# State mixer: f32 gates without bf16 parts, and one weighing in every second group moved from GpSimd to VectorE

**Profile.** One profiled execution on the slowest core, in us unless ns is written; L12 is line 12 of the kernel. 1 busy time (PEld: TensorE's weight loads), 2 busy tenths in 40 slices (PEclk: granted clock), 3 DMA queues, 4 the chain that ended last, 5 costly groups with the idle time before them and its releaser, 6 DMA issues.

```text
span 2014.0 us, 29799 instructions
## 1 busy us (share of the span) xinstructions
PE 1684.7 (84%) x8672; PEld 1114.5 (55%) x8672; DVE 1536.4 (76%) x2139; ACT 1373.5 (68%) x3420; POOL 1203.1 (60%) x788
## 2 busy tenths in 40 slices
PE   5089886777777871998899997999998899988999
PEld 4067742444444560677433335999544334337999
DVE  6123379899999880233799997999888999988887
ACT  2322197788888724222899996888547899978885
POOL 4735504999999847353499991000698799970000
PEclk9599999899999975998899999999999999999999
DMA  9123392887777512233244543553661444534553
GB/s 295 53 79 103 135 123 92 260 261 258 246 253 260 181 52 71 85 102 126 99 168 171 208 167 132 185 187 126 162 172 53 157 172 175 205 146 160 183 185 102
DMA packets 148803, 319.77 MB, mean 159 GB/s; under 512 B 15104, under 2 KB 86563, under 8 KB 140369
## 3 DMA queue, kind: packets, MB, share of 16 engines
q1 hardware_dynamic: 140498, 302.05, 46.2%
q0 software_dynamic: 8192, 16.30, 2.4%
HBM read 213.35 MB, written 105.51 MB: 158 GB/s over the span
## 4 chain that ended last, share of the span: by engine, by line
PE 37%; DVE 25%; POOL 12%; issue 11%; ACT 9%; DMA 5%; DVEq 1%; SPq 0%; POOLq 0%; PEldq 0%; ACTq 0%; PEld 0%
PE ps L2279 11%; DVE arena L1652 6%; PE ps L1957 6%; PE ps L1970 6%; DVE arena L1658 5%; DVE arena L1650 5%; PE ps L2253 5%; POOL slot_inputs L618 4%; DMA arena<-state_gates 3%; ACT stage L966 2%; POOL arena L697 2%; POOL arena L665 2%; PE ps L2101 2%; PE ps L2419 1%; DVE XN L1551 1%
## 5 line engine op out<-in xcount | busy, mean ns | idle before, releaser
L2197 PE MATMUL ps<-arena 128*128 128x512 f32 x512 | 250.8, 613 | 13.6 <-POOL arena L697 13.4
L705 POOL TENSOR_TENSOR arena<-arena 128x864 f32<-128x864 f32 x128 | 210.1, 1642 | 75.0 <-DVE arena L1650 71.4
L2188 PE MATMUL ps<-c_phiT,arena 128*128 128x512 f32 x512 | 243.9, 601 | 6.0 <-DVE arena L1652 5.5
L697 POOL TENSOR_TENSOR arena<-arena 128x1024 f32<-128x1024 f32 x128 | 246.6, 1928 | 0.0
L2279 PE MATMUL ps<-arena 128*128 128x128 f32 x2048 | 243.2, 279 | 0.0
L2279 PEld LDWEIGHTS ps<-arena 128*128 128x128 f32 x2048 | 238.3, 195 | 1.0 <-issue 1.0
L630 POOL DMA_INDIRECT token_outputs<-arena x128 | 124.3, 971 | 141.9 <-DVE arena L1480 108.0
L1039 ACT ACTIVATE arena<-arena 128x32 f32<-128x32 f32 x640 | 195.8, 311 | 0.0
L1588 DVE TENSOR_TENSOR_SCAN arena<-ps,arena 128x1024 f32<-128x1024 f32 x84 | 189.4, 2275 | 6.0 <-ACT ps L940 2.0
L726 POOL COPY arena<-arena 128x512 f32<-128x512 f32 x16 | 21.2, 1327 | 283.1 <-PE ps L2241 283.1
L2197 PEld LDWEIGHTS ps<-arena 128*128 128x128 f32 x512 | 88.1, 190 | 164.2 <-issue 96.0
(11 more groups left out here) (248 smaller groups left out, 3842.3 us busy)
## 6 DMA issues: line engine op xcount, KB each, us to landing
arena<-state_gates SPq DMA_DIRECT2D x128, 512.0 KB, 5.0
logit_rows<-arena SPq DMA_DIRECT2D x128, 512.0 KB, 2.6
arena<-logit_rows SPq DMA_DIRECT2D x32, 1024.0 KB, 4.8
XN<-logit_rows SPq DMA_DIRECT2D x32, 1024.0 KB, 4.8
XT<-state_gates SPq DMA_DIRECT2D x40, 512.0 KB, 4.2
arena<-value_rows SPq DMA_DIRECT2D x32, 512.0 KB, 5.4
arena<-slot_inputs SPq DMA_DIRECT2D x32, 258.0 KB, 2.9
arena<-in_L_ffn_w SPq DMA_DIRECT2D x32, 256.0 KB, 3.8
```

The source lines that it names most:

```text
L697: pool.tensor_tensor(Dd[:, r, :].rearrange("p (n q) -> p n q", q=PSLOT), Ed[:, r, :].rearrange("p (n q) -> p n q", q=PSLOT), over(rD[:, r, ...
L705: pool.tensor_tensor(Ed[:, r, PSLOT * NA:].rearrange("p (n q) -> p n q", q=PSLOT), Lc[:, r, PSLOT * NA:].rearrange("p (n q) -> p n q", q=P ...
L2188: ins = pe.matmul(pbank(2 * h + c), xts[:, r // 2, :], phiT[:, at:at + CHUNK], start=True, stop=True)
L2197: ins = pe.matmul(pbank(4 + 2 * h + c), xns[:, r // 2, :], Dd[:, r, CHUNK * c:CHUNK * (c + 1)], start=start, stop=stop, skip_group_check=True)
```

**Timings so far.**

| | before |
|---|---|
| median of 3 runs | 2016.6 us (2012.93 to 2019.25) |
| profiled execution: time, span | 2015.87 us, 2014.0 us |
| busy over the span: TensorE, VectorE, ScalarE, GpSimd | 1684.7, 1536.4, 1373.5, 1203.1 us |
| loop over states, 350 to 690 us: TensorE, VectorE, ScalarE, GpSimd | 257.29, 316.96, 277.51, 331.54 of 340 us |
| projections ahead of it, 272 to 332 us: the same | 49.58, 54.26, 48.10, 2.49 of 60 us |

**Task.**

```python
proj = uc @ W_xproj                      # uc: 256 channels
dt, Bm, Cm = jnp.split(proj, [DT_RANK, DT_RANK + D_STATE], axis=-1)   # 8, 16 and 16 wide
delta = jax.nn.softplus(dt @ W_dt + b_dt)
dA = jnp.exp(delta[..., None] * A)
dBu = delta[..., None] * Bm[:, :, None, :] * uc[..., None]
def step(h, inp):
    dA_t, dBu_t, C_t = inp
    h = dA_t * h + dBu_t
    y = jnp.einsum('bdn,bn->bd', h, C_t)
    return (h, y)
y = ys.transpose(1, 0, 2) + uc * D
```

**Modification.** C is no longer split into bf16 parts: the projection gives B, C and the step sizes once, in f32, and `split_bc` goes. The columns of C that ScalarE uses come from 32 f32 transposes, issued behind the second step-size product, instead of 32 bf16 matmuls behind the last. The spread uses f32 rows of C, four of them loaded from DRAM for each sequence into one of two buffers. Of two groups (32 states) GpSimd weighs 9 instead of 10 and VectorE 7 instead of 6. Transposing, weighing and adding back are signalled in halves of 512 columns.

```diff
-POOL_STATES, DVE_STATES = (1, 5, 7, 11, 15), (3, 9, 13)
+POOL_STATES, DVE_STATES = (1, 5, 7, 11, 15, 17, 21, 27, 31), (3, 9, 13, 19, 23, 25, 29)
+GATE_ROWS = sorted({n % DS for n in DVE_STATES})
...
+            def gate_rows(b):
+                for i, n in enumerate(GATE_ROWS):
+                    sp_.dma_start(C_rows[i:i + 1, b % 2, :], bvals[DS + n:DS + n + 1, TIME * b:TIME * (b + 1)]).then_inc(sem("C_rows%d" % (b % 2)), 16)
+
             sp_.wait_ge(sem("x_ps"), CHUNKS)
+            sp_.wait_ge(sem("bc"), 1)
             for g in range(SCANS):
                 b, d, n = unit(g)
+                if g in (NB, 2 * NB):
+                    gate_rows(g // NB - 1)
+                if d == 0 and n == 8 and 1 <= b < BATCH - 1:
+                    sp_.wait_ge(sem("bc"), 1 + DVE_TERMS // BATCH * b)
+                    gate_rows(b + 1)
...
-                act.activation(BCs[0:96, ds(b * TIME + CHUNK * h, CHUNK)], pbank(6 + h)[0:96, :], ACT.Copy).then_inc(sem("dts"), 1)
...
             def weigh_turned(g):
                 b, d, n = unit(g)
-                if g:
-                    act.wait_ge(sem("scan_sum"), g - 1)
-                act.wait_ge(sem("turned"), g // 2 + 1)
-                if g == 0:
-                    act.wait_ge(sem("BCs"), CHUNKS + 1)
-                for j in range(PER_BATCH):
-                    ins = act.activation(turned[:, j, :], pbank(j // 4)[:, P * (j % 4):P * (j % 4 + 1)], ACT.Copy,
-                                         scale=CT[:, PER_BATCH * b + j, n:n + 1])
-                ins.then_inc(sem("weighed"), 1)
+                for h in range(HALVES):
+                    act.wait_ge(sem("turned"), HALVES * (g // 2) + h + 1)
+                    for j in range(4):
+                        ins = act.activation(turned[:, 4 * h + j, :], pbank(h)[:, P * j:P * (j + 1)], ACT.Copy,
+                                             scale=CT[:, PER_BATCH * b + 4 * h + j, n:n + 1])
+                    ins.then_inc(sem("weighed"), 1)
 
             for v in range(CHUNKS - 1):
                 softplus(v)
+                if v == 1:
+                    output_gates()
+            act.wait_ge(sem("C_cols"), 2)
...
-                    if not (first and h == 0):
-                        split_bc(v - 1, b if h else b - 1, 1 - h)
...
             magnitude(0)
-            split_bc(CHUNKS - 1, BATCH - 1, 1)
...
             for v in range(1, CHUNKS):
                 steps(v)
+                if v == 1:
+                    pe.wait_ge(sem("dts"), CHUNKS)
+                    for j in range(TILES):
+                        at = 2 * DS * (j % 16)
+                        ins = pe.transpose(pbank(4 + j // 16)[:, at:at + 2 * DS], BCf[:, P * j:P * (j + 1)], ident[0:2 * DS, 0:2 * DS])
+                    ins.then_inc(sem("bc"), 1)
             pe.wait_ge(sem("sp1"), CHUNKS - 1)
-            pe.wait_ge(sem("BCs"), CHUNKS)
-
-            for j in range(TILES):
-                ins = pe.matmul(pbank(0)[:, DS * j:DS * (j + 1)], BCs[0:96, P * j:P * (j + 1)], row32[:, DS:2 * DS], start=True, stop=True)
-            ins.then_inc(sem("bc"), 1)
...
             def spread(g):
                 b, d, n = unit(g)
-                pe.wait_ge(sem("weighed"), g // 2 + 1)
-                for h in range(HALVES):
-                    ins = pe.matmul(pbank(h), row32[:, DS + n:DS + n + 1].to_broadcast([96, P]),
-                                    BCs[0:96, TIME * b + CHUNK * h:TIME * b + CHUNK * (h + 1)], start=True, stop=True)
+                pe.wait_ge(sem("C_rows%d" % (b % 2)), 16 * len(GATE_ROWS) * (b // 2 + 1))
+                i = GATE_ROWS.index(n)
+                for h in range(HALVES):
+                    pe.wait_ge(sem("weighed"), HALVES * (g // 2) + h + 1)
+                    ins = pe.matmul(pbank(h), ident[0:len(GATE_ROWS), i:i + 1].to_broadcast([len(GATE_ROWS), P]),
+                                    C_rows[:, b % 2, CHUNK * h:CHUNK * (h + 1)], start=True, stop=True)
                 ins.then_inc(sem("bc"), 1)
```

More of the change, by code:

```diff
@@ L37 @@
 CONV_PAD = DCONV - 1
-LOW = 96 + RANK + 1
+LOW = 2 * DS + RANK + 1
+WIDE = 104
 HEADS, HD = 16, 8
@@ L54 @@
 SCANS = GROUPS * DS
-POOL_STATES, DVE_STATES = (1, 5, 7, 11, 15), (3, 9, 13)
-TURNED_STATES, POOL_TERMS, DVE_TERMS = SCANS // 2, GROUPS * len(POOL_STATES), GROUPS * len(DVE_STATES)
+POOL_STATES, DVE_STATES = (1, 5, 7, 11, 15, 17, 21, 27, 31), (3, 9, 13, 19, 23, 25, 29)
+TURNED_STATES, POOL_TERMS, DVE_TERMS = HALVES * SCANS // 2, BATCH * len(POOL_STATES), BATCH * len(DVE_STATES)
+GATE_ROWS = sorted({n % DS for n in DVE_STATES})
 NW = 6
@@ L138, in build @@
         tri = sb("tri", [P, P], BF16)
-        row32 = sb("row32", [96, 32], BF16)
         onesb = sb("onesb", [P, P], BF16)
@@ L144, in build @@
         zero = sb("zero", [P, ROW])
-        W_bc3 = sb("W_bc3", [P, DT, LOW])
-        one_row = sb("one_row", [P, LOW], BF16)
+        W_low = sb("W_low", [P, DT, WIDE])
+        one_row = sb("one_row", [P, WIDE], BF16)
         A_neg = sb("A_neg", [P, DT, DS])
@@ L182, in build @@
         tri_f = cut([P])
-        row32_f = cut([32])[0:96, :]
         loads[0].append((tri_f, a["k_tri"]))
-        loads[1].append((row32_f, a["k_row32"]))
         cut = Cut()
@@ L218, in build @@
         delta2 = cut([BATCH * TIME])
-        BCs = cut([TOKENS], BF16)
+        C_rows = cut([2, TIME])[0:len(GATE_ROWS), :, :]
         sp_ln = XT[:, :, CONV_PAD:]
@@ L225, in build @@
         cacc = delta[:, 2560:2560 + DT * CHUNK].rearrange("p (d t) -> p d t", d=DT)
-        bcf = delta[:, 3584:3584 + CHUNK]
-        bcm = delta[:, 2304:2560].bitcast(BF16)
         cut.at = 0
@@ L409, in nth @@
         def nth(g, states):
-            return g // DS * len(states) + states.index(g % DS)
+            return g // (DT * DS) * len(states) + states.index(g % (DT * DS))
         def unit(g):
@@ L505, in _ @@
             for v in range(CHUNKS):
-                sp_.wait_ge(sem("dts"), 2 * (v + 1))
+                sp_.wait_ge(sem("dts"), v + 1)
                 sp_.dma_start(bvals[:, CHUNK * v:CHUNK * (v + 1)], BCf[:, CHUNK * v:CHUNK * (v + 1)]).then_inc(sem("stored"), 16)
             sp_.wait_ge(sem("stored"), 16 * CHUNKS)
+            def gate_rows(b):
+                for i, n in enumerate(GATE_ROWS):
+                    sp_.dma_start(C_rows[i:i + 1, b % 2, :], bvals[DS + n:DS + n + 1, TIME * b:TIME * (b + 1)]).then_inc(sem("C_rows%d" % (b % 2)), 16)
             sp_.wait_ge(sem("x_ps"), CHUNKS)
+            sp_.wait_ge(sem("bc"), 1)
             for g in range(SCANS):
                 b, d, n = unit(g)
+                if g in (NB, 2 * NB):
[3 more added lines that the diff above has]
+                    gate_rows(b + 1)
                 if g >= NB:
@@ L514, in _ @@
                 sp_.dma_start(Bs[:, g % NB, :], bvals[n, TIME * b:TIME * (b + 1)].partition_broadcast(P)).then_inc(sem(f"row_in{g % NB}"), 16)
-                if n in POOL_STATES:
+                if g % (DT * DS) in POOL_STATES:
                     i = nth(g, POOL_STATES)
@@ L663, in input_term @@
                     else:
-                        hold(pool, sem("turned"), (g - NW) // 2 + 1)
+                        hold(pool, sem("turned"), HALVES * ((g - NW) // 2 + 1))
                 pool.tensor_tensor(w[g % NW], dtu[:, g // DS % 2, :], Bs[:, g % NB, :], ALU.mult).then_inc(sem("scan_in"), 1)
@@ L681, in _ @@
                     input_term(g + 2)
-                if g and (g - 1) % DS in POOL_STATES:
+                if g and (g - 1) % (DT * DS) in POOL_STATES:
                     output_term(g - 1)
@@ L944, in output_gates @@
                 act.wait_ge(sem("bc"), 1)
-                act.activation(W_in[:, :], pbank(0), ACT.Copy).then_inc(sem("BCs"), 1)
+                for h in range(2):
+                    act.activation(W_in[:, 256 * h:256 * (h + 1)].rearrange("p (a n) -> p a n", n=DS),
+                                   pbank(4 + h).rearrange("p (a n) -> p a n", n=2 * DS)[:, :, DS:], ACT.Copy).then_inc(sem("C_cols"), 1)
             def skip(q):
@@ L954, in step_sizes @@
                 b, d = q // DT, q % DT
-                act.wait_ge(sem("weighed"), (DS * (q - 1) + 6) // 2)
+                act.wait_ge(sem("weighed"), HALVES * (DS * (q - 1) + 6) // 2)
                 act.activation(pbank(0, 2), dlt[d][:, TIME * b:TIME * (b + 1)], ACT.Copy).then_inc(sem("scan_fill"), 1)
@@ L974, in _ @@
             decay(1)
-            output_gates()
-            act.wait_ge(sem("BCs"), CHUNKS)
+            act.wait_ge(sem("dts"), CHUNKS)
             skip(0)
@@ L1431, in derive @@
                 dve.wait_ge(sem("consts1"), 16 * len(loads[1]))
-                dve.tensor_copy(W_bc3[:, :, 96:96 + RANK], W_x[:, :, 0:RANK])
-                dve.memset(W_bc3[:, :, 96 + RANK:97 + RANK], 0.0)
+                dve.tensor_copy(W_low[:, :, 0:2 * DS], W_x[:, :, RANK:RANK + 2 * DS])
+                dve.tensor_copy(W_low[:, :, 2 * DS:2 * DS + RANK], W_x[:, :, 0:RANK])
+                dve.memset(W_low[:, :, 2 * DS + RANK:WIDE], 0.0)
```

(55 more changed lines are left out.)

**Forecast.** The prediction took GpSimd to set the pace in the loop over states, with VectorE close behind. It summed 2016.6 - 2 (move of weighing) - 1.5 (spread and halves) to about 2013 us, range 2004 to 2021.

**Effect.** The edit cost 1.3% of the run time.

| | before | after |
|---|---|---|
| median | 2011.76 us (10 runs) | 2039.1 us (10 runs) |
| ratio, 95% interval | | 1.0131 [1.0108, 1.0154] |
| profiled execution: time, span | 2015.87, 2014.0 us | 2042.77, 2041.0 us |
| loop over states: first input term to last scan's end | 349.24 to 700.17 us | 350.63 to 726.80 us |
| VectorE's idle time ahead of its products with C | 8.3 us (7 of 24) | 34.6 us (28 of 28) |

The loop starts 1.4 us later and is 376.2 instead of 350.9 us long. These 25.2 us and the 1.4 us are nearly all of the 27.0 us by which the spans differ.

The account below looks back on a forecast made before the run.

Parts of the forecast that it names:

- VectorE and GpSimd set the pace, and the move shifts it from one to the other: Loop over states: GpSimd leads, VectorE close behind; moving one weighing every second group makes VectorE lead, 42.1 against 39.5 us.
- the gain of 2 us that the move was to bring: Early groups of the loop, where GpSimd alone is full: moving weighing to VectorE gains about 2 us.
- The longer spread is roughly paid for by the hand-over in halves; 1 to 2 us of gain: TensorE in the loop: earlier starts of ScalarE and the spread's first half roughly offset f32 cost; 1 to 2 us gained.
- The path to a slower end that the prediction named: Changed groups: VectorE's work and the longer spread hold up shared banks, 2 us in each of four; about 2025 us.
- Nothing is gained ahead of the loop: Before the loop: dropping bf16 splitting frees some 4 us after the projections, but 32 f32 transposes delay the loads; nothing gained.

**Why the prediction was wrong.**

Main cause: a spread of C became 1.92 instead of 0.62 us long on TensorE. Turning a state, adding the one before and spreading C, in that order, then take 4.7 us to the end of the spread (medians 4.72 and, before, 4.00 us), and VectorE's product with C waits for it every time (34.6 us at 28 of 28 products in the loop, where it was 8.3 us at 7 of 24). With only the spread put back to one bf16 matmul per half, the kernel took 2009.8 us, as before (ratio 0.9987 [0.9972, 1.0003]); with that bf16 matmul issued four times over, 1.92 us long again, it took 2038.9 us, as the change. The granted clock in the first 80 us of the loop was 0.78 in the trace of the change and 0.88 before, but that is not the main cause: with the bf16 matmul issued four times it was 0.87, and the time was still the change's.

- **VectorE and GpSimd set the pace, and the move shifts it from one to the other.** Right for the kernel before, and for the change with a short spread: there VectorE works 175.06 and GpSimd 172.39 of 180 us, where it had been 171.86 and 175.06, and the time stays. In the change as made neither is full any more (162.72 and 160.63). But the gain of 2 us that the move was to bring did not show: the new division alone, in the kernel before, took 2017.2 us, a small loss (1.0028 [1.0013, 1.0043]).
- **The longer spread is roughly paid for by the hand-over in halves; 1 to 2 us of gain.** This is the step that failed, in its size and in its overlap. It compared a bf16 piece of 385 ns with an f32 piece of 606 ns and did not count the pieces: a spread has two of the first and four of the second, 0.62 and 1.92 us. The term was counted as 1 to 2 us of gain; with all else as changed, the f32 spread cost 2039.1 - 2009.8 = 29.3 us. It also set the spread's extra time against ScalarE's earlier start, as if the weighing still stood between turning and spread. But the add of the state before lies between them on the same engine: 1.72 us of adding after 1.1 us of turning. With halves, the first half is weighed by the time the add ends: ahead of its spreads TensorE has no idle time (0.0 us; 10.0 us before). From there on TensorE alone counts, and the whole 1.92 us of the spread shows. The halves brought the spread's start forward, from 524.74 - 521.35 = 3.39 us after the start of turning to 521.46 - 518.75 = 2.71 us, a gain of 0.68 us; the spread's end lost 1.98 - 0.61 - 0.68 = 0.69 us. Over 28 spreads that is 28 x 0.69 = 19 us (an estimate), most of the 25.2 us by which the loop grew.
- **The path to a slower end that the prediction named** (about 2025 us) held the longer spread, but charged it to the four groups with a fourth product, 2 us each. It acts in all eight: with three products in every group and the f32 spread left as changed, the kernel still took 2027.7 us, 14.5 us over the kernel before. The fourth product makes it worse (11 us more) though it costs nothing that can be seen beside a short spread. With the f32 spread, the profiled executions show where it goes: 28 instead of 24 products are 4.9 us more work on VectorE (34.2 and 29.3 us) and 6.4 us more waiting for the spread (34.6 and 28.2 us), and the loop is 376.2 instead of 365.7 us long. Why the same work is absorbed beside a short spread is not shown.
- **Nothing is gained ahead of the loop.** Right within the noise. In the projections VectorE's busy time fell from 54.26 to 37.32 of 60 us, and yet the first taps of a chunk still follow each other after 6.57 us, before (297.73, 304.30) and after, since the chain of a chunk runs through ScalarE's copies, taps and activations as well. Behind them the transposes (L2072) stand on the chain, and the first row of B (the transfer) starts at 345.44 instead of 344.07 us:

```profile
305.62 0.66 DVE XN L1543
...
312.19 0.66 DVE XN L1543
...
329.21 2.08 PE ps L2072 x32
...
345.44 4.95 DMA arena<-state_gates
```

The 1.4 us by which the loop starts later is no clear cost: the five other kernels with the same start began it between 348.0 and 350.9 us, the kernel before at 349.2. With the division and a short spread put back, what remains of the change took 2012.3 us (0.9997 [0.9978, 1.0015]): no gain that can be seen.

The length of the f32 spread could have been read from the trace of the kernel before: an add of one state, four f32 pieces of the same width, takes 1.73 us on the chain there (at 532.53 us). The Trainium skill, "FP8 and Floating Point Precision", section "TensorE Precision Notes", says that true f32 takes four passes through the array. This case's trace agrees: four f32 pieces of a spread and eight bf16 matmuls of the same width (four for each half) both take 1.92 us.

**What to carry to other kernels.**

An engine that is not the fullest can still set the pace (TensorE, 84% busy late in the loop, beside VectorE's 90% and GpSimd's 89%) where its instructions stand in a fixed order inside a loop of hand-overs: add up what it executes between two hand-overs (here turn, add, spread and the product behind them) and compare that with the period, not its busy share. Here a pair of states with a spread took 6.20 us from one turn to the next (median), where it had taken 5.79 us before and took 5.57 us in the change with a bf16 spread. When an operation on such a path grows, ask what stands ahead of it in its own engine's queue; a wait for another engine that the operation shows today (here for ScalarE) is room only until the queue ahead of it is as long. Replacing a cheap but long-winded bf16 preparation by f32 moves the cost from a pause of VectorE to every later use on TensorE. The three bf16 parts, stacked on 96 partitions, had been summed by the same two bf16 matmuls of a spread, in 0.62 us.

**What was not expected of the hardware.**

- The f32 spread contracts over 4 partitions, the add over 128, and their pieces take the same time (medians 587 and 592 ns): fewer partitions made a matmul no shorter here.
- Reading every second bf16 value (the upper halves of f32 words) as the moving operand costs nothing visible: where the bf16 matmul was issued four times, its median was 382 ns, as from the packed rows of the kernel before.
- Exchanging two blocks of TensorE's order, with the same work, went with a granted clock of 0.86 instead of 0.95 late in the loop, and with 2088.2 instead of 2039.1 us. Over the loop TensorE had become idle for 31.0 us ahead of the spreads, in waits for ScalarE; that this made the clock fall is argued, not shown.
